# The sum of the two expert outputs of a token, in the tail, made by VectorE instead of GpSimd

**Profiler page.** The page is one execution under the profiler, slowest core; times in us unless marked ns, Lnnn a source line. Parts: engine busy times, 40 slices in busy tenths (PEclk is TensorE's granted clock), DMA queues, the critical chain, the costliest instruction groups (busy, mean ns, idle before and its releaser), DMA issues. The chain is left out here.

```text
span 613.0 us, 15717 instructions
## 1 busy us (share of the span) xinstructions
PE 510.4 (83%) x4582; PEld 384.4 (63%) x4583; DVE 423.2 (69%) x1147; ACT 313.0 (51%) x667; POOL 303.0 (49%) x511
## 2 busy tenths in 40 slices
PE   3473899999999999998888757979999999999910
PEld 2242566666666666665554425669999999999910
DVE  5253578888888888888541536668878887888815
ACT  2103466666666666665445514516666666666610
POOL 5423244776777776766353271523444443434445
PEclk9558899999999999999676896979999999999975
DMA  8119111222222222222010029501212112121147
GB/s 236 57 59 340 50 57 63 76 70 79 69 69 70 76 81 76 70 81 74 29 34 23 10 60 408 155 22 39 59 51 60 55 53 59 47 63 55 38 152 259
DMA packets 43235, 53.35 MB, mean 87 GB/s; under 512 B 7489, under 2 KB 35206, under 8 KB 42800
## 3 DMA queue, kind: packets, MB, share of 16 engines
q1 hardware_dynamic: 32992, 36.24, 18.3%
q0 software_dynamic: 4960, 13.82, 6.9%
q10 hardware_dynamic: 5232, 2.63, 1.5%
HBM read 26.04 MB, written 12.14 MB: 62 GB/s over the span
## 5 line engine op out<-in xcount | busy, mean ns | idle before, releaser
L615 ACT ACTIVATE prob<-st 128x768 f32<-128x768 f32 x128 | 103.9, 811 | 111.9 <-PE st L1136 109.0
L779 DVE TENSOR_REDUCE m<-mx 128x6 f32<-128x768 f32 x128 | 122.1, 954 | 53.3 <-PE mx L1132 48.6
L574 POOL DMA_INDIRECT ydram<-yo,xr x75 | 74.1, 988 | 107.4 <-ACT yo L736 104.5
L1125 PE MATMUL st<-qk 26*128 26x256 f32 (+1 forms) x512 | 59.7, 308 | 27.9 <-ACT prob L615 9.3
L1125 PEld LDWEIGHTS st<-qk 26*128 26x128 f32 x512 | 42.5, 194 | 58.6 <-issue 25.6
L1129 PE MATMUL mx<-qk 24*128 24x128 f32 (+1 forms) x512 | 67.5, 343 | 10.0 <-DMA qk<-hl 5.2
L477 POOL DMA_INDIRECT routed<-pay,pos_i x64 | 65.2, 1018 | 17.0 <-issue 16.0
L725 ACT ACTIVATE gl<-fgl 128x384 f32<-128x384 f32 x75 | 39.4, 525 | 51.3 <-DVE fgl L1048 51.3
L1369 PE MATMUL pv<-we,actT 128*128 x450 | 62.4, 275 | 1.2 <-ACT actT L729 1.2
L1369 PEld LDWEIGHTS pv<-we,actT 128*128 128x128 f32 x450 | 60.6, 191 | 1.7 <-issue 1.7
L1154 PE MATMUL pv<-prob,vaug 128*18 128x256 f32 (+1 forms) x1024 | 58.6, 350 | 0.0
(11 more groups left out here) (165 smaller groups left out, 1191.8 us busy)
## 6 DMA issues: line engine op xcount, KB each, us to landing
qk<-hl SPq DMA_DIRECT2D x192, 64.0 KB
xr<-routed SPq DMA_DIRECT2D x77, 65.0 KB, 1.8
we<-in_we POOLq DMA_DIRECT2D x1, 4608.0 KB, 17.0
be_row<-in_be SPq DMA_DIRECT2D x1, 4608.0 KB, 20.1
be_row<-ydram SPq DMA_DIRECT2D x16, 256.0 KB, 5.2
we<-in_we SPq DMA_DIRECT2D x1, 2304.0 KB, 8.5
x2T_all<-x2T SPq DMA_DIRECT2D x16, 128.0 KB, 2.0
out<-be_row ACTq DMA_DIRECT2D x8, 256.0 KB, 3.9
```

What stands on the lines that cost most here:

```text
L574: gp.indirect_dma_start(out=ydram, out_offset=bass.IndirectOffsetOnAxis(ap=xr[:, k, D:D + 1].bitcast(U32), axis=0), in_=yo[:, k, :], in_of ...
L615: sc.activation(prob[:, c % 4], st[:, :, 0:PCOLS], ACT.Exp).then_inc(sem("exp"), 1)
L779: ve.tensor_reduce(m3[:, c // 4, first:first + 2, :], mx[:, :, 0:3 * P].rearrange("p b (k c) -> p b k c", k=3), AX.X, ALU.max, negate=True ...
L1125: mm(st[:, jj, cols], qk[rows, p, g, 1, keys], qk[rows, p, g, 0, kb * P:S], start=(kb == 0), stop=False)
```

**Timings so far.**

- median of 3 runs: 614.95 us (610.26 to 615.37)
- profiled execution, its own time: 614.79 us
- span of its profile: 613.0 us
- busy, PE / DVE / ACT / POOL: 510.4 / 423.2 / 313.0 / 303.0 us
- busy from 585 to 613 us, PE / DVE / ACT / POOL: 0.40 / 10.68 / 0.40 / 14.08 us
- bytes moved by DMA from 585 us to the end: 6.29 MB

**Reference program.**

```python
x = x + attention(layernorm(x))
xf = layernorm(x).reshape(-1, 128)
ys = geglu(xf @ Ws1 + bs1) @ Ws2 + bs2              # shared expert
top_val, top_idx = top_k((xf @ Wr + br) / 1.5, 2)   # two experts a token
w = einsum('nke,nk->ne', one_hot(top_idx, 12), softmax(top_val))
act = geglu(einsum('nd,edh->enh', xf, We1) + be1[:, None, :])
yE = einsum('enh,ehd->end', act, We2) + be2[:, None, :]
yr = einsum('end,ne->nd', yE, w)                     # the sum over the two experts
out = x + ys + yr
```

**Patch.** GpSimd's eight adds are taken out, and VectorE makes them: for each chunk it waits for the two loads, adds `y2` to `y1`, waits for that add to be done, and adds `x1_all`, which it also did before. Loads, stores and their sizes are the same.

```diff
--- before.py
+++ after.py
@@ -581,11 +581,6 @@
             for t in range(N_TILES - N_TILES % TURNS, N_TILES):
                 send(t, t % TURNS)
 
-            for c in range(NFC):
-                pool.wait_ge(sem(f"xr_landed{c}"), 16 * len(range(c, N_TILES + 2, TURNS)) + 32)
-                cols = slice(c * FT * D, (c + 1) * FT * D)
-                gp.tensor_tensor(out=y1[:, cols], in0=y1[:, cols], in1=y2[:, cols], op=ALU.add).then_inc(sem("y_summed"), 1)
-
 
         @block.scalar
         def _(eng):
@@ -1065,8 +1060,10 @@
 
             dve.wait_ge(sem("x1_done"), NFC)
             for c in range(NFC):
+                dve.wait_ge(sem(f"xr_landed{c}"), 16 * len(range(c, N_TILES + 2, TURNS)) + 32)
+                cols = slice(c * FT * D, (c + 1) * FT * D)
+                ve.tensor_tensor(out=y1[:, cols], in0=y1[:, cols], in1=y2[:, cols], op=ALU.add).then_inc(sem("y_summed"), 1)
                 dve.wait_ge(sem("y_summed"), c + 1)
-                cols = slice(c * FT * D, (c + 1) * FT * D)
                 ve.tensor_tensor(out=y1[:, cols], in0=y1[:, cols], in1=x1_all[:, cols], op=ALU.add).then_inc(sem("out_ready"), 1)
```

**Outcome.** The kernel now needs 1.0% less time.

| | before | after |
|---|---|---|
| median of 20 runs | 614.75 us (609.45 to 621.47) | 608.15 us (603.85 to 617.12) |
| ratio after / before | | 0.9899, 95% interval 0.9872 to 0.9926 |
| span of the profile | 613.0 us | 604.1 us |
| start of the first load of the tail | 589.26 us | 583.29 us |
| tail, from there to the end of the span | 23.7 us | 20.8 us |

A forecast was written before the change was run, and what follows sets the result against it. The prediction took the tail's end to be bound by DMA engines already full with stores, so only the gap and thinner slices could be gained: 614.95 - 1.2 = 613.7 us, range 610.0 to 615.6 us.

The forecast's parts named there:

- what the stores could move forward: At the end of the tail: closing the gap before the last store and thinner slices around it gains 0.6 to 1.3 us.
- whatever lies behind the landing of the last store: From the last store's landing to the end of the span: the prediction gave no term for any change there.
- VectorE's adds: In the tail: without GpSimd both adds of a chunk take 2 x 0.69 = 1.38 us, about 1.5 us with the wait.
- The rival: In the tail: memory traffic causes VectorE's 1.50 us adds; sixteen take 24 us, time about 624 us; slower by over 1%: 0.03.
- The transfers: In the tail: the same bytes pass through DMA engines already full, so stores can't follow VectorE's earlier end by that much.
- Ahead of the tail: Before the last 24 us: the prediction said the change acts only in the tail, so no gain was counted here.

**Why the prediction was wrong.**

The forecast was a gain of 1.2 us, from 614.95 to 613.7 us, in a range from 610.0 us up. Measured were 608.15 us and a ratio of 0.9899 (0.9872 to 0.9926), that is 6.2 us. Of these, 2.7 us are shown in the tail, the stretch from the first load of the expert outputs to the end, and 2.2 us of them come from how GpSimd closes the program. The other 3.5 us must lie ahead of the tail (between the first two traces it was 6.0 us); they go with TensorE's granted clock and are not shown to be the work of the change.

**The main cause of the gain in the tail.** The tail became shorter by 2.7 us in the mean of three traces each (23.8 to 21.1 us), and 2.2 us of that lie behind the landing of the last store (2.6 us before, 0.4 us after). There the program waited for GpSimd. At the end of the program each engine has a DRAIN, an instruction that ends only once the engine's last instruction has ended. GpSimd's ends 6.2 us after that, and the closing semaphore instructions of GpSimd and of all the other engines came only after it in every trace. Before, the last instruction was the add of the last chunk, which ended at 606.50 us; the DRAIN ended at 612.7 us, while the last store had landed at 610.3 us. After, it is a scatter of results that ended at 582.06 us, and the DRAIN was over at 588.3 us, hidden under loads and stores. With all sums on VectorE but one clear of a single element a partition on GpSimd at the end, the stretch behind the last landing was 2.5 us again and the tail took 22.9 us. With the early half of the sums on GpSimd and the late half on VectorE the DRAIN stayed hidden, that stretch was 0.4 us and the tail took 21.3 us.

**The step that failed.** The prediction counted only what the stores could move forward, 0.6 to 1.3 us, and took whatever lies behind the landing of the last store as unchanged: the term for it was nothing, without a reason. It was 2.2 us, GpSimd's closing DRAIN. The sign of it stood in the profile of before: the chain of waits stopped at 607.65 us, the last store landed at 610.3 us, and the span ended at 613.0 us. With this term the forecast would have been 614.95 - 1.2 - 2.2 = 611.55 us, inside the stated range; that the measured time fell below the range took the difference ahead of the tail as well, which the prediction had also put at nothing.

**VectorE's adds: right.** It was forecast that VectorE takes 0.69 us an add once GpSimd no longer works beside it, and not the mean of 1.50 us that the kernel before showed. All sixteen took 0.69 us, under loads and stores at some 356 GB/s. The rival, that VectorE's slow adds came from memory traffic and that the time would be about 624 us, fell. The Trainium skill says in "SBUF — State Buffer", section "Who interferes with whom", that a VectorE instruction with two inputs in SBUF contends with a GpSimd instruction that reads SBUF, and that the order of issue decides which of them waits. The traces agree: both adds have two SBUF inputs, and VectorE's took 1.74 us in the median beside GpSimd's and 0.69 us without it. In the kernel before, the one VectorE add that began 0.04 us ahead of a GpSimd add (at 596.80 us) took 0.69 us, and the GpSimd add 1.77 us; those that began 0.07 to 0.51 us behind one took 1.73 to 1.75 us. Further on one add of each began every 1.67 us, which is less than 0.69 + 1.26 = 1.95 us, so the two still overlapped in part.

**The transfers: about right, at the low end.** It was forecast that the same bytes through full DMA engines leave only 0.6 to 1.3 us to gain, though VectorE would be done 1.6 to 2.1 us earlier (at 605.5 to 606 us, not at 607.65 us). To the landing of the last store it was 0.7 us in the first pair of traces (21.1 to 20.4 us) and 0.5 us in the mean of three each (21.22 to 20.75 us). VectorE's adds ended 1.3 us earlier in the tail, less than forecast, and not the whole of that reached the stores.

**Ahead of the tail: not foreseen, and not shown to come from the change.** Of the 8.9 us between the first two spans 6.0 lie there, in code that the change doesn't touch, and 5.6 of them are there by the end of attention. TensorE's granted clock, at one of its two levels (1.2 and 2.4 GHz) at a time, was 0.72 in the mean from 290 to 345 us before, and 0.94 after. Two further traces, one of each kernel, had 0.78 there and began the tail at 587.6 (before) and 587.2 us (after). The kernel after, timed twice more, gave ratios of 0.9925 and 0.9961, and the kernel before against itself 0.9983 and 0.9991; the tail's 2.7 us alone are a ratio of 0.9956. Over 86 executions with a clock on record the kernel after lies 2.9 us (1.8 to 4.0) below the kernel before at the same granted clock, about what the tail alone gives. The mean clock itself was 0.919 before and 0.927 after. Whether the change shifts how often the lower clock is granted during attention, or chance did, stays open. The range of the prediction left little room for either: single runs of the kernel before alone reach from 609.45 to 621.47 us.

**What to carry to other kernels.**

Account for the whole span: where the chain of waits or the last landing ends well ahead of it, look up the closing instructions, which no view of busy time shows. An engine with a long closing DRAIN should get its last instruction early enough for it to end under other work; here GpSimd's needed 6.2 us, and moving only the late half of its adds was enough to leave 0.4 us instead of 2.6 us behind the last store. Before a small difference is explained, compare the granted clock of each stretch and look how far the unchanged part of the program differs.

**What was unexpected in the hardware.**

- GpSimd's closing DRAIN ended 6.2 us after its last instruction in all eight traces, whether that was an indirect DMA, a 128x512 add, or a clear of 128x1 elements that itself took 0.10 us. VectorE's DRAIN ended with its last add or within 0.1 us of it (1.16 us long in the kernel before, 0.73 us in the kernel after), ScalarE's took 0.15 us, SyncE's 0.01 us. What GpSimd does in these 6.2 us the traces don't show.
- Between the two engines the loss was larger on VectorE: its 128x512 add went from 0.69 to 1.74 us, GpSimd's from 1.26 us to at most 1.77 us.
